# One block for the projections and the first attention of a two-layer transformer kernel: the first item loaded by GpSimd, later stages' weights and blanks spread behind items 3 to 15

## The chip, the cores and the metric

The kernel runs on one core of one Trainium2 chip. The metric is the device time in microseconds (us) of one execution. The kernel before takes 1457.2 us (median of three runs, 1456.6 to 1459.31).

## The reference, cut to what matters

```python
x = x + attention(layernorm(x), ctx, ctx, pad_mask, mask, L0 weights, 16 heads)     # heads of 16
x = x + moe(layernorm(x), 64 experts, top 4)
x = x + attention(layernorm(x), ctx, ctx, L1 weights, 16 heads)                     # heads of 64
x = x + moe(layernorm(x), 8 experts, top 1)
# first attention, x and ctx of shape (4, 512, 256), float32:
q = (query @ w_q + b_q).reshape(B, S, n_heads, d_k).transpose(0, 2, 1, 3)
k = (key @ w_k + b_k).reshape(B, S, n_heads, d_k).transpose(0, 2, 1, 3)
v = (value @ w_v + b_v).reshape(B, S, n_heads, d_k).transpose(0, 2, 1, 3)
scores = jnp.einsum('bhqd,bhkd->bhqk', q, k) / jnp.sqrt(jnp.float32(d_k))
scores = scores + padding_mask + lookahead_mask
out = jnp.einsum('bhqk,bhkd->bhqd', jax.nn.softmax(scores, axis=-1), v)
```

The change touches only the first line: its projections (q, k, v) and its attention up to the product with v. They fill the first 328 us of the profile.

## The kernel before

Five engines run programs of their own and wait for each other on semaphores: PE (TensorE), DVE (VectorE), ACT (ScalarE), POOL (GpSimd) and SP (SyncE, which issues transfers). The program is a row of blocks; at the end of a block every engine waits for all others before it goes on.

**Projections** (`project_stage`, L131 to L381, one block). For each of the four images b, PE turns the context (L216) and the normalized x (L223) and computes keys (L234), values (L243) and queries (L256). ACT adds the biases and writes each of q and k twice, in float32 and in bfloat16 (L288, L289, L302, L304). DVE splits the float32 value into three bfloat16 parts (`split`, L349 to L353) and writes the values with their bias into `vp` (L373). SP saves all of it to device memory: keys (L183, signal `k_saved`), four transfers of values (L187, `v_saved`), queries (L192, `q_saved`), in this order for each image. At the end SP waits until all of these have landed (L195). POOL waits for the last split of the keys and then adds mask and padding into `maskb` (L205, four instructions).

**First attention** (`masked_attention_stage`, L400 to L572, the next block). The work is 16 items, four heads of one image each, n = 4 * image + quad; an item is 16 units of 128 queries by 512 keys, u = 0 to 255. One unit is: a score matmul on PE (L497); DVE adds the mask, negates and takes the minimum (L542, `lifted`); POOL subtracts the row's maximum (L485, `shifted`); PE turns the block, four transposes (L505, four units behind the scores, LAG_T); ACT takes the exponential (L565). Three PSUM banks hold scores (SB) and three hold turned blocks (TB). After an item's 16 units PE multiplies with v in two parts of 16 matmuls (L518, at u = 21 and u = 28 counted from the item's start), ACT copies the result (L572), PE turns it (L528) and DVE divides (L549, L551).

SP's order in this block is written out by hand: item 0 (12 transfers of queries and keys, L450, and one of values, L454), five small loads for the next stage (L457 to L461), then item n = 1 to 15, each when the scores of item n - 2 are done; behind item 1 two weights of the second layer (L467), and behind each of items 1 to 12 three of the 36 transfers that fill scratch rows with blanks for the experts' stages (L469). POOL fills the blanks' sources first (L475, L476), and adds the masks of the next image at units 16, 20, 24 and 28 of each image but the last (L483).

Of the kernel before, what the change touches and what calls it, by code (L numbers as in the profile page):

```python
# [5 lines left out]
P = 128  # L6
# [123 lines left out]
def project_stage(nc, c, io, d):  # L130

    with ExitStack() as ctx:
# [4 lines left out]
        w = {n: st.sb(n, [P, KD, D]) for n in "qkv"}  # L137
        bcol = {n: st.sb("bcol" + n, [P, KD]) for n in "qk"}
        bq4 = st.sb("bq4", [P, KD])
        bv = st.sb("bv", [P, D])  # L140
        x, c4 = [st.sb(f"x{b}", [P, NT, D]) for b in range(B)], st.sb("c4", [P, NT, D])
        xT = st.sb("xT", [P, KD, S])
        q1, k1, rest = st.sb("q1", [P, KD, S]), st.sb("k1", [P, KD, S]), [st.sb(f"rest_{n}", [P, KD, S]) for n in "kq"]
        qp, kp = st.sb("qp", [P, 3, KD, S], BF16), st.sb("kp", [P, 3, KD, S], BF16)
        vp = st.sb("vp", [P, NT, HEADS, PAD0])
        TILES = B * NT
        stats, mv = st.sb("stats", [P, TILES, 6]), st.sb("mv", [P, TILES, 2])
        var, half, rstd = (st.sb(n, [P, TILES]) for n in ("var", "half", "rstd"))
        tx, tc, pq, pk = ([st.ps(f"{n}{k}") for k in range(KD)] for n in ("tx", "tc", "pq", "pk"))
        s_x = [s[f"x_in{b}"] for b in range(B)]  # L150

        with nc.Block() as block:
            @block.sync
            def _(sp):
                def load_x(b):
                    sp.dma_start(x[b][:, :, :], io["x"][b].rearrange("(t p) f -> p t f", p=P)).then_inc(s_x[b], 16)

                def load_c(b):
                    if b >= 1:
                        sp.wait_ge(s["turned_c"], b)  # L160
                    sp.dma_start(c4[:, :, :], io["ctx_1024"][b].rearrange("(t p) f -> p t f", p=P)).then_inc(s["c_in"], 16)

                def load_w(name):
                    sp.dma_start(w[name][:, :, :], io[f"L0_xattn_w_{name}"].rearrange("(k p) f -> p k f", p=P)).then_inc(s[f"w{name}_in"], 16)

                load_c(0)
                load_x(0)
                load_w("k")
                with nc.allow_non_contiguous_dma(reason="256 biases as columns"):
                    for name in "qk":  # L170
                        sp.dma_start(bcol[name][:, :], io[f"L0_xattn_b_{name}"].rearrange("(k p) -> p k", p=P)).then_inc(s["bias_qk"], 16)
                load_w("v")
                load_w("q")
                for b in range(1, B):
                    load_x(b)
                sp.dma_start(bv[:, :], io["L0_xattn_b_v"].rearrange("(a f) -> a f", a=1).to_broadcast([P, D])).then_inc(s["bias_v"], 16)
                load_c(1)
                sp.dma_start(mask[:, :, :], io["mask_1x1xSxS2_fk0"].rearrange("x y (t p) s -> p (x y t) s", p=P)).then_inc(s["mask_in"], 16)
                for b in range(B):
                    sp.dma_start(pad[:, b, :], io["mask_Bx1x1xS2_ff0"][b, 0].to_broadcast([P, S])).then_inc(s["mask_in"], 16)  # L180
                for b in range(B):
                    sp.wait_ge(s["k_split"], b + 1)
                    sp.dma_start(d["kp"][b].rearrange("j (k p) s -> p (j k) s", p=P),  # L183
                                 kp[:, :, :, :].rearrange("p j k s -> p (j k) s")).then_inc(s["k_saved"], 16)
                    sp.wait_ge(s["v_out"], NT * b + NT)
                    for q in range(QUADS):
                        sp.dma_start(d["v0"][b, q].rearrange("(t p) f -> p t f", p=P),  # L187
                                     vp[:, :, 4 * q:4 * q + 4, :].rearrange("p t h f -> p t (h f)")).then_inc(s["v_saved"], 16)
                    if b + 2 < B:
                        load_c(b + 2)  # L190
# [6 lines left out]
            @block.gpsimd  # L197
            def _(pool):
                nc.gpsimd.memset(vp[:, :, :, :].rearrange("p t h f -> p (t h f)"), 0.0).then_inc(s["blank"], 1)
                pool.wait_ge(s["blank"], 1)  # L200
                nc.gpsimd.memset(vp[:, :, :, DH0:DH0 + 1].rearrange("p t h f -> p (t h) f"), 1.0).then_inc(s["blank"], 1)
                pool.wait_ge(s["mask_in"], 16 * (B + 1))
                pool.wait_ge(s["k_split"], B)
                for t in range(NT):
                    nc.gpsimd.tensor_tensor(maskb[:, t, :], mask[:, t, :], pad[:, 0, :], ALU.add).then_inc(s["mask_made"], 1)  # L205
                pool.wait_ge(s["mask_made"], NT)

            @block.tensor
            def _(pe):
                def turn_c(b):  # L210
                    pe.wait_ge(s["c_in"], b * 16 + 16)
                    if b >= 1:
                        pe.wait_ge(s["v_out"], NT * b)
                    for k in range(KD):
                        for t in range(NT):
                            last = nc.tensor.transpose(tc[k][:, t * P:(t + 1) * P], c4[:, t, k * P:(k + 1) * P], c["ident"][:, :])  # L216
                    last.then_inc(s["turned_c"], 1)

                def turn_x(b):
                    pe.wait_ge(s["scaled"], b + 1)  # L220
                    for k in range(KD):
                        for t in range(NT):
                            last = nc.tensor.transpose(tx[k][:, t * P:(t + 1) * P], x[b][:, t, k * P:(k + 1) * P], c["ident"][:, :])  # L223
                    last.then_inc(s["turned_x"], 1)

                def keys(b):
                    if b == 0:
                        pe.wait_ge(s["wk_in"], 16)
                    pe.wait_ge(s["cT_out"], KD * b + KD)
                    if b >= 1:  # L230
                        pe.wait_ge(s["k_out"], 2 * KD * b)
                    for m in range(KD):
                        for k in range(KD):
                            last = nc.tensor.matmul(pk[m][:, :], w["k"][:, k, m * P:(m + 1) * P], c["ctx"][:, b, k, :],  # L234
                                                    start=k == 0, stop=k == KD - 1)
                        last.then_inc(s["k_mm"], 1)

                def values(b):
                    if b == 0:
                        pe.wait_ge(s["wv_in"], 16)  # L240
# [20 lines left out]
                for b in range(B):  # L261
# [6 lines left out]
                    if b + 1 < B:  # L268
                        turn_c(b + 1)
# [1667 lines left out]
```

## Time and profile before

| | |
|---|---|
| median of three runs | 1457.2 us |
| the profiled execution | 1456.43 us |
| its span in the trace | 1454.7 us |
| busy: PE, DVE, ACT, POOL | 1380.1, 776.9, 657.1, 549.2 us |
| the block of projections | 2.5 to about 73 us |
| the block of the first attention | about 73 to 328 us |

How to read it: the span is what the trace covers; the execution is 1.7 us longer. An engine's busy time counts no waits. In a timeline a row gives the start, the duration, the engine, the line, what is written from what, and in brackets how long the engine stood idle before it and who released it. SPq rows are the issuing of a transfer, not its flight. A "landing" is the time from the issue to the semaphore of the receiver.

### The profile page before, as it was taken

What the parts mean: (1) busy time and instruction counts of PE and PEld (TensorE: products, weight loads), DVE (VectorE), ACT (ScalarE), POOL (GpSimd) and SP (SyncE); (2) the same over time, 40 slices, a digit from 0 to 9 for tenths busy, and PEclk for the clock granted to TensorE, in tenths of its full rate; (3) what the DMA queues carried; (4) which work ended last, traced back from release to release, by engine and by line L of the source; (5) the groups of instructions that cost most, each with busy time, mean ns of one, the idle gap of its engine ahead of it and who ended that gap; (6) DMA issues with size and microseconds to landing.
All of it is one profiled execution on the core that took longest, in us unless ns stands there. A gap on an engine that the chain in (4) does not pass through costs nothing. (4 is left out here: it accounts for less than half of the span.)

```text
span 1454.7 us, 23046 instructions
## 1 busy us (share of the span) xinstructions
PE 1380.1 (95%) x7248; PEld 911.0 (63%) x7248; DVE 776.9 (53%) x2162; ACT 657.1 (45%) x1443; POOL 549.2 (38%) x719
## 2 busy tenths in 40 slices
PE   7779999999996999998899999999999999999997
PEld 4446676667765777776444444444444677667886
DVE  7657777767821333332577677677656386521111
ACT  3446666653332323322467666666666212332221
POOL 0177878750772000004546636634344101222111
PEclk9979999999998999999999999999999999999999
DMA  7776555513765888987612122110110342112440
GB/s 256 231 225 205 157 194 170 168 30 115 260 244 186 283 283 277 286 281 264 235 66 88 58 73 73 60 58 30 41 48 1 68 165 73 40 50 73 150 168 25
DMA packets 176501, 209.31 MB, mean 144 GB/s; under 512 B 25285, under 2 KB 149993, under 8 KB 176400
## 3 DMA queue, kind: packets, MB, share of 16 engines
q1 hardware_dynamic: 141328, 153.93, 33.4%
q10 hardware_dynamic: 26624, 33.56, 6.4%
q0 software_dynamic: 8448, 20.55, 4.2%
q8 instruction: 53, 0.87, 0.2%
q14 instruction: 48, 0.39, 0.1%
HBM read 125.57 MB, written 84.97 MB: 145 GB/s over the span
## 5 line engine op out<-in xcount | busy, mean ns | idle before, releaser
L1224 POOL TENSOR_SCALAR a_prob<-a_prob,a_recip 128x512 f32<-128x512 f32 x256 | 174.7, 695 | 207.0 <-DVE a_recip L1357 206.5
L1425 ACT ACTIVATE a_prob<-a_ps_s,a_nmax 128x512 f32<-128x512 f32 x256 | 174.2, 686 | 88.2 <-DVE a_nmax L1352 80.5
L565 ACT ACTIVATE a_pT<-a_ps_t 128x512 f32<-128x512 f32 x256 | 150.3, 601 | 101.5 <-PE a_ps_t L505 92.2
L485 POOL TENSOR_SCALAR a_low<-a_low,a_nmax 128x512 f32<-128x512 f32 x256 | 173.9, 701 | 57.0 <-DVE a_nmax L542 57.0
L1352 DVE TENSOR_REDUCE a_nmax<-a_ps_s 128x1 f32<-128x512 f32 x256 | 163.6, 681 | 47.4 <-PE a_ps_s L1270 47.2
L1279 PEld LDWEIGHTS a_ps_t<-c_ident,a_prob 128*128 128x128 f32 x1024 | 109.6, 140 | 100.8 <-issue 61.6
L505 PE MATMUL a_ps_t<-c_ident,a_low 128*128 128x128 f32 x1024 | 155.1, 274 | 1.1 <-POOL a_low L485 1.1
L505 PEld LDWEIGHTS a_ps_t<-c_ident,a_low 128*128 128x128 f32 x1024 | 129.1, 142 | 24.7 <-POOL a_low L485 3.0
L1279 PE MATMUL a_ps_t<-c_ident,a_prob 128*128 128x128 f32 x1024 | 140.1, 280 | 1.8 <-POOL a_prob L1224 0.9
L1061 DVE COPY e_xT<-e_ps_x 128x512 f32<-128x512 f32 x64 | 44.2, 691 | 176.2 <-PE e_ps_x L977 176.2
L1366 DVE COPY a_pT<-a_ps_t 128x512 f32<-128x512 f32 x128 | 88.3, 690 | 82.5 <-PE a_ps_t L1279 82.1
L988 PE MATMUL e_ps_h<-e_xT,e_w 128*128 128x256 f32 x512 | 128.8, 395 | 2.9 <-issue 1.7
L1270 PE MATMUL a_ps_s<-a_kT,a_qT 64*128 64x512 f32 x512 | 127.5, 615 | 2.3 <-ACT a_prob L1425 1.6
L1310 PE MATMUL a_ps_o<-a_pT,a_v 128*64 128x512 f32 x512 | 123.8, 605 | 1.3 <-ACT late_o L1445 1.3
L497 PE MATMUL a_ps_s<-a_ks,a_qs 96*128 96x512 bf16 x256 | 99.2, 390 | 18.9 <-DMA a_ks<-scratch_kp 18.9
L988 PEld LDWEIGHTS e_ps_h<-e_xT,e_w 128*128 128x128 f32 x512 | 93.1, 192 | 34.7 <-DVE e_xT L1061 13.4
L542 DVE CUSTOM_DVE_ANT_0 a_low<-a_ps_s,c_maskb 128x512 f32<-128x512 f32 x128 | 84.1, 690 | 43.1 <-PE a_ps_s L497 42.9
L1208 POOL DMA_INDIRECT late_o<-scratch_y,c_slots x16 | 15.6, 977 | 226.4 <-POOLq L1898 221.8
L542 DVE CUSTOM_DVE_ANT_0 a_low<-a_ps_s,a_maskb 128x512 f32<-128x512 f32 x128 | 84.1, 690 | 30.7 <-PE a_ps_s L497 30.7
L1435 ACT COPY a_pT<-a_ps_t 128x512 f32<-128x512 f32 x128 | 75.0, 586 | 45.8 <-PE a_ps_t L1279 45.7
L772 POOL DMA_INDIRECT scratch_xe<-r_xn,r_slot_write x64 | 64.1, 1002 | 62.5 <-DVE r_slot_write L644 43.9
L1270 PEld LDWEIGHTS a_ps_s<-a_kT,a_qT 64*128 64x128 f32 x512 | 44.0, 186 | 53.7 <-issue 48.3
(282 smaller groups left out, 2139.8 us busy)
## 6 DMA issues: line engine op xcount, KB each, us to landing
scratch_xe<-a_blank SPq DMA_DIRECT2D x36, 512.0 KB, 4.6
e_w<-in_L_ffn_w SPq DMA_DIRECT2D x64, 256.0 KB, 2.8
e_rows<-scratch_xe SPq DMA_DIRECT2D x64, 256.0 KB, 4.1
scratch_y<-e_y ACTq DMA_DIRECT2D x64, 256.0 KB, 4.0
e_w<-in_L_ffn_w SPq DMA_DIRECT2D x64, 128.0 KB, 3.4
a_kT<-scratch_kT SPq DMA_DIRECT2D x16, 512.0 KB, 3.6
a_v<-scratch_v SPq DMA_DIRECT2D x16, 512.0 KB, 4.4
a_qs<-scratch_qp SPq DMA_DIRECT2D x96, 64.0 KB, 3.1
```

What stands on the lines that cost most here:

```text
L485: nc.gpsimd.tensor_scalar(low[u % LOW][:, :], low[u % LOW][:, :], -1.0, nmax[:, u:u + 1], ALU.mult, ALU.add).then_inc(s["shifted"], 1)
L497: nc.tensor.matmul(ps_s[u % SB][:, :], qs[n % 2][:, h, t * P:(t + 1) * P], ks[n % 2][:, h, :], start=True, stop=True).then_inc(s["scores"], 1)
L505: op = nc.tensor.transpose(ps_t[w % TB][:, k * P:(k + 1) * P], low[w % LOW][:, k * P:(k + 1) * P], c["ident"][:, :])
L542: nc.vector.tensor_tensor_reduce(out=low[u % LOW][:, :], in0=ps_s[u % SB][:, :], in1=maskb[b % 2][:, t, :], scale=-1.0, scalar=3.0e38, op0 ...
L565: nc.scalar.activation(pT[n % 2][h][:, :, t * P:(t + 1) * P], ps_t[w % TB][:, :].rearrange("p (k s) -> p k s", k=NT), ACT.Exp).then_inc(s[ ...
L988: last = nc.tensor.matmul(ps_h[i % 2][:, m * CAP0:(m + 1) * CAP0], w1[i][:, k, m * I0:(m + 1) * I0], xT[i % 2][:, k, :], start=k == 0, sto ...
L1224: nc.gpsimd.tensor_scalar(prob[w % PROBS][:, h, :], prob[w % PROBS][:, h, :], recip[:, 2 * w + h:2 * w + h + 1], 1.0, ALU.mult, ALU.mult). ...
L1270: nc.tensor.matmul(ps_s[u % 2][h][:, :], qT[n % 2][rows_h, a, t * P:(t + 1) * P], kT[n % 2][rows_h, a, :], start=True, stop=True).then_inc ...
L1279: op = nc.tensor.transpose(ps_t[h][:, k * P:(k + 1) * P], prob[w % PROBS][:, h, k * P:(k + 1) * P], c["ident"][:, :])
L1310: op = nc.tensor.matmul(ps_o[h * DH1:(h + 1) * DH1, :], v[n % 3][:, k, head * DH1:(head + 1) * DH1], pT[pair % 2][:, h, k, :], start=k == ...
L1352: nc.vector.tensor_reduce(nmax[:, 2 * u + h:2 * u + h + 1], ps_s[u % 2][h][:, :], AX, ALU.max, negate=True).then_inc(s["maxed"], 1)
L1425: nc.scalar.activation(prob[u % PROBS][:, h, :], ps_s[u % 2][h][:, :], ACT.Exp, bias=nmax[:, 2 * u + h:2 * u + h + 1], accum_out=total[:, ...
```

## The change

Both stages now return functions that write engine programs, and one block holds both. There is no wait of all engines between them; each hand-over is a semaphore.

- POOL, in place of waiting for the last split of the keys, waits until image 0's keys, values and queries are saved, issues item 0's 13 transfers itself, and then adds the masks.
- SP issues item 1 behind image 2's queries and ahead of image 3's keys and values. Image 3's queries are saved behind item 2's queries and keys. The next stage's small loads stand behind item 3, the two weights behind items 4 and 5, the blanks four each behind items 6 to 14.
- PE leaves image 3's queries out of the projections and computes them behind the first three score matmuls. DVE splits them at units 21 and 28.
- POOL adds the next image's masks at units 44, 48, 52 and 56 in place of 16 to 28.
- ACT waits at unit 16 until all keys and values are saved and at unit 28 for the split of image 3's queries, since its buffers `pT` now share memory with the projections' buffers. The PSUM banks are dealt in another order. Buffers of the attention that are needed early are allocated ahead of the projections.

```diff
     def programs(block):
...
                     if b + 2 < B:
                         load_c(b + 2)
+                if b < B - 1:
                     sp.wait_ge(s["q_split"], b + 1)
                     sp.dma_start(d["qp"][b].rearrange("j (k p) s -> p (j k) s", p=P),
                                  qp[:, :, :, :].rearrange("p j k s -> p (j k) s")).then_inc(s["q_saved"], 16)
-                for n, count in (("k_saved", B), ("q_saved", B), ("v_saved", QUADS * B)):
-                    sp.wait_ge(s[n], 16 * count)
+                if b == 2:
+                    load_queries_and_keys(sp, c, d, 1)
+                    load_values(sp, c, d, 1)
...
                 pool.wait_ge(s["mask_in"], 16 * (B + 1))
-                pool.wait_ge(s["k_split"], B)
+            for n, count in (("k_saved", 1), ("v_saved", QUADS), ("q_saved", 1)):
+                pool.wait_ge(s[n], 16 * count)
+            load_queries_and_keys(pool, c, d, 0)
+            load_values(pool, c, d, 0)
                 for t in range(NT):
                     nc.gpsimd.tensor_tensor(maskb[:, t, :], mask[:, t, :], pad[:, 0, :], ALU.add).then_inc(s["mask_made"], 1)
-                pool.wait_ge(s["mask_made"], NT)
...
+                if b < B - 1:
                     dve.wait_ge(s["q_out"], 2 * KD * (b + 1))
                     split(q1, qp, rest[1]).then_inc(s["q_split"], 1)
...
+                load_queries_and_keys(sp, c, d, n)
+                if n == 2:
+                    sp.wait_ge(early["q_split"], B)
+                    sp.dma_start(d["qp"][B - 1].rearrange("j (k p) s -> p (j k) s", p=P),
+                                 last["parts"][:, :, :, :].rearrange("p j k s -> p (j k) s")).then_inc(early["q_saved"], 16)
                         sp.wait_ge(s["pv"], n - 1)
+                load_values(sp, c, d, n)
...
-                    for block, filled in blanks[3 * n - 3:3 * n]:
+                if n >= 6:
+                    for block, filled in blanks[4 * n - 24:4 * n - 20]:
                         sp.dma_start(block, filled[:, :]).then_inc(s["blank_out"], 16)
...
+            pe.wait_ge(early["xT_out"], KD * B)
+            pe.wait_ge(early["q_out"], 2 * KD * (B - 1))
+            pe.wait_ge(early["k_out"], 2 * KD * B)
                 for u in range(UNITS + LAG_N + NU):
+                if u == SB:
+                    for m in range(KD):
+                        last_queries(m)
                     if u < UNITS:
                         n, h, t = u // NU, u % NU // NT, u % NT
-                        if u % NU == 0:
-                            pe.wait_ge(s_in[n % 2], (n // 2 + 1) * (LOADS * 16))
+                    if u == 0:
+                        pe.wait_ge(s["in_first"], LOADS * 16)
+                    elif u % NU == 0:
+                        pe.wait_ge(s_in[n % 2], (n + 1) // 2 * (LOADS * 16))
...
+                    if w == NU:
+                        act.wait_ge(early["v_saved"], 16 * QUADS * B)
+                        act.wait_ge(early["k_saved"], 16 * B)
+                    if w == NU + 3 * NT:
+                        act.wait_ge(early["q_split"], B)
...
-            for stage in (project_stage, masked_attention_stage):
-                stage(nc, c, io, d)
+                project, early, last = project_stage(nc, c, io, d)
+                attention = masked_attention_stage(nc, c, io, d, early, last)
+                with nc.Block() as block:
+                    project(block)
+                    attention(block)
```

POOL's program where the two stages meet, before (`pj` is the projections' prefix, `a0` and `a` the attention's):

```order
L201 MEMSET pj_vp 128x64 [waits pj_blank]
L205 TENSOR_TENSOR c_maskb<-c_mask,c_pad 128x512 [waits pj_k_split,pj_mask_in]
L205 TENSOR_TENSOR c_maskb<-c_mask,c_pad 128x512 x3
L152 UNCONDITIONAL_BRANCH [waits pj_mask_made]
L473 UNCONDITIONAL_BRANCH [waits barrier_Pool_Activation_PE_DVE_SP_gather]
L475 MEMSET a_blank 128x1024
L476 MEMSET a_skipped 128x1032
L485 TENSOR_SCALAR a_low<-a_low,a_nmax 128x512 [waits a0_lifted] x16
```

and now (the pair of a_qs and a_ks stands there six times):

```order
L210 MEMSET pj_vp 128x64 [waits pj_blank]
L419 DMA a_qs<-scratch_qp 16x4x512 [waits pj_v_saved,pj_q_saved,pj_k_saved,pj_mask_in]
L419 DMA a_ks<-scratch_kp 16x4x512
...
L426 DMA a_v<-scratch_v 128x4x128
L217 TENSOR_TENSOR c_maskb<-c_mask,c_pad 128x512 x4
L503 UNCONDITIONAL_BRANCH
L505 MEMSET a_blank 128x1024
L506 MEMSET a_skipped 128x1032
L517 TENSOR_SCALAR a_low<-a_low,a_nmax 128x512 [waits a0_lifted] x44
```

Thirteen transfers stand ahead of the masks and the two memsets, and the wait of all engines is gone.

PE's program at the end of image 3 and the beginning of the attention, as it is now (the four queries rows of `pq` stood at the end of the projections before, ahead of the wait of all engines):

```order
L254 MATMUL pj_ps_tc1<-pj_v,c_ctx 128x256 x4
L520 UNCONDITIONAL_BRANCH
L543 MATMUL a0_ps_s0<-a0_ks0,a0_qs0 128x512 [waits pj_k_out,a0_in_first,pj_q_out,pj_xT_out]
L543 MATMUL a0_ps_s1<-a0_ks0,a0_qs0 128x512
L543 MATMUL a0_ps_s2<-a0_ks0,a0_qs0 128x512
L524 MATMUL pj_ps_pq0<-pj_xT,pj_q 128x512 x2
L524 MATMUL pj_ps_pq1<-pj_xT,pj_q 128x512 x2
L543 MATMUL a0_ps_s0<-a0_ks0,a0_qs0 128x512 [waits a0_lifted]
L543 MATMUL a0_ps_s1<-a0_ks0,a0_qs0 128x512 [waits a0_lifted]
L551 MATMUL a0_ps_t0<-c_ident,a0_low0 128x128 [waits a0_shifted]
```

The queries of image 3 now lie between the third and the fourth score matmul.

SP's program from image 2's queries to the end of the projections, as it is now (again six pairs of a_qs and a_ks):

```order
L200 DMA scratch_qp<-pj_qp 128x6x512 [waits pj_q_split]
L419 DMA a_qs<-scratch_qp 16x4x512
L419 DMA a_ks<-scratch_kp 16x4x512
...
L426 DMA a_v<-scratch_v 128x4x128
L190 DMA scratch_kp<-pj_kp 128x6x512 [waits pj_k_split]
L194 DMA scratch_v<-pj_vp 128x4x128 [waits pj_v_out]
L194 DMA scratch_v<-pj_vp 128x4x128 x3
L467 UNCONDITIONAL_BRANCH
```

Item 1's 13 transfers stand ahead of the last keys and values.

## Rows read from the trace of the kernel before

**Rows 1.** The timeline of PE where the two stages meet
```profile
56.60 3.62 PE L243 MATMUL pj_ps_tc<-pj_v,c_ctx 128*128 128x256 f32 x16
60.05 3.60 PE L256 MATMUL pj_ps_pq<-pj_xT,pj_q 128*128 128x512 f32 x8
81.41 2.62 PE L497 MATMUL a_ps_s<-a_ks,a_qs 96*128 96x512 bf16 x5 [17.76 <-DMA a_ks<-scratch_kp]
83.83 1.06 PE L505 MATMUL a_ps_t<-c_ident,a_low 128*128 128x128 f32 x4
...
89.33 0.38 PE L497 MATMUL a_ps_s<-a_ks,a_qs 96*128 96x512 bf16 x1
89.56 0.60 PE L505 MATMUL a_ps_t<-c_ident,a_low 128*128 128x128 f32 x4
89.99 0.38 PE L497 MATMUL a_ps_s<-a_ks,a_qs 96*128 96x512 bf16 x1
...
94.61 0.39 PE L497 MATMUL a_ps_s<-a_ks,a_qs 96*128 96x512 bf16 x1 [1.17 <-DMA a_ks<-scratch_kp]
...
98.66 1.92 PE L518 MATMUL a_ps_o<-a_pT,a_v 128*32 128x512 f32 x16
```
**Rows 2.** Stretches: window, length, busy us (count) by engine, PEclk, DMA share, GB/s
```profile
20.00:25.00 5.00, 3.63 (x14) 1.63 (x13) 4.62 (x22) 2.99 (x5) 0.00 (x0) 1.00 0.77 268
25.00:31.00 6.00, 5.33 (x9) 2.26 (x10) 5.02 (x17) 1.88 (x4) 0.00 (x0) 0.72 0.98 276
...
45.00:60.00 15.00, 14.76 (x61) 9.87 (x60) 11.16 (x17) 7.55 (x14) 0.00 (x0) 1.00 0.68 212
81.00:88.00 7.00, 6.58 (x24) 4.16 (x25) 4.76 (x15) 1.71 (x3) 4.64 (x7) 0.54 0.92 243
109.50:124.00 14.50, 14.50 (x115) 9.91 (x113) 10.68 (x33) 9.38 (x17) 10.69 (x17) 1.00 0.53 175
```
**Rows 3.** SP's timeline: issues of image 0's queries, image 2's queries and item 0
```profile
32.25 0.36 SPq L192 DMA_DIRECT2D scratch_qp<-pj_qp  x1
...
57.52 0.36 SPq L192 DMA_DIRECT2D scratch_qp<-pj_qp  x1
...
62.05 3.33 SPq L187 DMA_DIRECT2D scratch_v<-pj_vp  x4
68.96 0.36 SPq L192 DMA_DIRECT2D scratch_qp<-pj_qp  x1
73.14 0.33 SPq L450 DMA_DIRECT2D a_qs<-scratch_qp  x1
...
79.08 0.43 SPq L454 DMA_DIRECT2D a_v<-scratch_v  x1
```
**Rows 4.** Transfers: tile, queue, count, size, median us from issue to landing
```profile
scratch_qp<-pj_qp SPq DMA_DIRECT2D x4, 768.0 KB, 3.7
a_ks<-scratch_kp SPq DMA_DIRECT2D x96, 64.0 KB, 3.0
```
**Rows 5.** POOL's timeline: masks, memsets, and indirect transfers of the next stage
```profile
60.85 4.93 POOL L205 TENSOR_TENSOR c_maskb<-c_mask,c_pad 128x512 f32<-128x512 f32 x4 [56.33 <-DVE pj_kp L353]
73.14 0.95 POOL L475 MEMSET a_blank<- 128x1024 f32 x1 [7.35 <-POOLq L152]
...
366.71 0.98 POOL L772 DMA_INDIRECT scratch_xe<-r_xn,r_slot_write  x1 [0.30 <-issue]
```
**Rows 6.** DVE's timeline from image 2's queries to the attention's first unit
```profile
54.20 1.23 DVE L349 TENSOR_TENSOR pj_rest_q<-pj_q,pj_qp 128x1024 f32<-128x1024 f32 x1 [3.40 <-ACT pj_qp L304]
...
60.62 1.41 DVE L373 TENSOR_TENSOR pj_vp<-pj_ps_tc,pj_bv 128x256 f32<-128x256 f32 x4
64.98 1.88 DVE L349 TENSOR_TENSOR pj_rest_q<-pj_q,pj_qp 128x1024 f32<-128x1024 f32 x1 [2.96 <-ACT pj_qp L304]
66.94 0.69 DVE L351 CAST pj_qp<-pj_rest_q 128x1024 bf16<-128x1024 f32 x1
...
82.06 0.69 DVE L542 CUSTOM_DVE_ANT_0 a_low<-a_ps_s,c_maskb 128x512 f32<-128x512 f32 x1 [13.12 <-PE a_ps_s L497]
```

More of the change, by code:

```diff
@@ new lines, in project_stage @@
+        bcol = {n: st.sb("bcol" + n, [P, KD]) for n in "qk"}
+        bq4, bv = st.sb("bq4", [P, KD]), st.sb("bv", [P, D])
+        st.sb("between", [P, 586])
+        q1, rest_q = st.sb("q1", [P, KD, S]), st.sb("rest_q", [P, KD, S])
+        qp = st.sb("qp", [P, 3, KD, S], BF16)
+        w = {"k": wk, "v": wv, "q": wq}
+        rest = [rest_k, rest_q]
+        tx, pk, tc, pq = ([st.ps(f"{n}{k}") for k in range(KD)] for n in ("tx", "pk", "tc", "pq"))
+        s_x = [s[f"x_in{b}"] for b in range(B)]
@@ L309, in _ @@
-            @block.vector
-            def _(dve):
-                v = nc.vector
-                def statistics(first, last):
-                    for i in range(first * NT, last * NT):
-                        if i % NT == 0:
-                            dve.wait_ge(s_x[i // NT], 16)
-                        v.bn_stats(stats[:, i, :], x[i // NT][:, i % NT, :])
-                    v.drain()
-                def deviations(first, last):
-                    tiles = range(first * NT, last * NT)
-                    some = slice(first * NT, last * NT)
-                    for i in tiles:
-                        v.bn_aggr(mv[:, i, :], stats[:, i, :])
+        @block.scalar
@@ new lines, in _, with statistics, deviations @@
+        @block.vector
+        def _(dve):
+            v = nc.vector
+            def statistics(first, last):
+                for i in range(first * NT, last * NT):
+                    if i % NT == 0:
+                        dve.wait_ge(s_x[i // NT], 16)
+                    v.bn_stats(stats[:, i, :], x[i // NT][:, i % NT, :])
+                v.drain()
+            def deviations(first, last):
+                tiles = range(first * NT, last * NT)
+                some = slice(first * NT, last * NT)
+                for i in tiles:
+                    v.bn_aggr(mv[:, i, :], stats[:, i, :])
+                v.drain()
+                v.tensor_scalar(var[:, some], mv[:, some, 1], 1e-5, None, ALU.add)
+                v.drain()
+                v.tensor_scalar(rstd[:, some].bitcast(I32), var[:, some].bitcast(I32), -0.5, float(0x5F3759DF), ALU.mult, ALU.add)
+                v.drain()
+                for _ in range(3):
+                    v.tensor_tensor(half[:, some], rstd[:, some], rstd[:, some], ALU.mult)
+                    v.drain()
+                    v.tensor_tensor(half[:, some], half[:, some], var[:, some], ALU.mult)
@@ new lines, in scale, with split @@
+            def scale(b):
+                for t in range(NT):
+                    i = b * NT + t
+                    last = v.tensor_scalar(x[b][:, t, :], x[b][:, t, :], mv[:, i, 0:1], rstd[:, i:i + 1], ALU.subtract, ALU.mult)
+                last.then_inc(s["scaled"], 1)
+            def split(src, parts, rest):
+                v.tensor_tensor(rest[:, :, :], src[:, :, :], parts[:, 0], ALU.subtract)
+                v.drain()
+                v.tensor_copy(parts[:, 1], rest[:, :, :])
+                v.drain()
+                return v.tensor_tensor(parts[:, 2], rest[:, :, :], parts[:, 1], ALU.subtract)
@@ L380, in _ @@
                     dve.wait_ge(s["q_out"], 2 * KD * (b + 1))
                     split(q1, qp, rest[1]).then_inc(s["q_split"], 1)
+    return programs, s, dict(w=w["q"], xT=xT, banks=pq, whole=q1, parts=qp, rest=rest_q)
 NU = 4 * NT
@@ L575 @@
+    return programs
 class Router:
```

648 lines of the change are left out of this document (327 added, 321 removed).

## Prediction

> **What bounds the kernel now.** I read the busy times first: PE is busy for 1380.1 us of the 1454.7 us span, so only a stretch where PE stands still, or runs on a low clock, can give much. The timeline of PE shows the longest such stretch, and it is where the two stages meet: image 3's queries start at 60.05 and take 3.60, and the first score matmul comes at 81.41, after 17.76 us of idleness that a transfer of keys ended [rows 1]. SP's timeline says why [rows 3]: the last queries are issued at 68.96, land 3.7 us later [rows 4], all engines meet, and item 0's thirteen transfers are issued from 73.14 to 79.51. The table of stretches adds a second cost: from 81 to 88 PE has a granted clock of 0.54, near the lower of its two levels (1.2 GHz), after the idle time, and 1.00 (2.4 GHz) in the steady attention [rows 2]. A third is the wait of 1.17 us at 94.61, where item 1 begins before its keys have landed [rows 1]. Later, from 109.5 to 124, PE is busy for all of 14.50 us [rows 2]; nothing that SP's transfers do there is waited for.
>
> **The stall, the clock and item 1.** I build the new time of one event, the first score matmul of item 1 (unit 16), which stands at 94.61. PE ends the values of image 3 at 60.05, where its queries began. At full clock a score takes 0.23 before the transposes start, four transposes 0.43, a unit 0.66 (89.33, 89.56, 89.99) [rows 1]. Three scores: 60.05 + 0.7 = 60.75. The queries that are moved in: 3.45 net of their pipelined end, 64.2. The score of unit 3: 64.43. Units 4 to 15, 12 x 0.66 = 7.9: unit 16 stands at 72.3. That is 22.3 us earlier. The same from its parts: 17.76 of idleness; 1.17 of waiting; and 3.2 for the low clock, since 81.41 to 94.61 is 13.2 us, less 1.17, against 4 x 0.23 + 7.9 = 8.8 at full clock: 22.1. All of it is on the path that sets the end, since PE is busy from there on; PE's work itself doesn't change. For the steady part of the attention and all later stages I take no change.
>
> **Does item 0 arrive in time?** POOL may start when image 0's queries have landed: 32.25 + 3.7 = 36.0 [rows 3, 4]. A direct transfer issued by POOL is not in the trace. The nearest row is its indirect transfer of 128 rows, 0.98 with 0.30 before it, 1.28 in all [rows 5]; a load of queries or keys has 64 rows of 1 KB, the one of values 512 pieces. From below SP's 0.49 for each (73.14 to 79.51, by 13) is the bound [rows 3], from above I double the indirect one, 2.56. I take 1.28, the row of the same engine: 13 x 1.28 = 16.6, so the last issue ends at 52.6 and lands by 56 at 3.0 [rows 4]. PE wants it at 60.05, slack 4. At 2.56 it would end at 69.3.
>
> **Do the masks arrive?** Behind the transfers stand four mask additions, 4.93, and two memsets of about 0.95 [rows 5]: 52.6 + 4.9 + 1.9 = 59.4. DVE wants the first mask after its last values, 60.62 + 1.41 = 62.0 [rows 6]; POOL's first subtraction can start at 62.0 + 0.7 = 62.7. Slack 3.3 if nothing slows POOL. DVE itself has little slack: unit 0 is lifted at 62.7 and subtracted (about 0.7) by 63.5, and PE wants the latter for its first transposes at 64.65, so 1.1 is left.
>
> **The collision, the one cost I put into the sum.** In the profile before, one DVE instruction overlapped a mask addition on POOL: image 3's first subtraction, at 64.98, took 1.88 where the one at 54.20 took 1.23; the masks ended at 65.78 [rows 5, 6]. So an overlap cost DVE 0.65. The Trainium skill (SBUF — State Buffer, Who interferes with whom) says that VectorE with two inputs in SBUF and GpSimd reading there exclude each other for a whole instruction; the trace agrees, 1.88 being 1.23 and about the rest of the mask. Now the masks run from 52.6 to 57.5 and DVE starts its subtraction at 54.20, then is busy without a gap until 62.0, so up to three mask additions fall on it. Bounds: nothing, if POOL is done before 54.2; 3 x 1.23 = 3.7, less 1.1 of slack = 2.6. I take three times the measured 0.65, less the slack, 2.0 - 1.1 = 0.9.
>
> **The other edits.** The split of image 3's queries on DVE, 1.23 + 0.69 behind unit 21 and 1.23 behind unit 28 [rows 6], lies beside the two parts of the product with v, 1.92 each on PE [rows 1], in which DVE has no unit to do: nothing, at most 1. ACT's four activations of those queries lie between PE's queries and its fourth turned block: nothing. Saves of image 3's keys and values wait for item 1's loads: SP issues those from 57.9 for 13 x 0.49 = 6.4, then keys (0.36) and values (3.33 for four [rows 3]) until 68.0, landing by 71.7. ACT wants them at unit 16 turned, 72.3 + 4 x 0.66 + 0.5 = 75.4: slack 3.7, nothing. Item 1's loads land by 67.3, wanted at 72.3. Blanks and weights were hidden behind busy PE in items 1 to 12 and are so in items 3 to 14, with an item of 14.5 us between loads: nothing either way; the masks' new units likewise, up to 0.4.
>
> **The sum.** 1456.43 of the profiled execution less 22.3 plus 0.9 = 1435.0. The median stands 0.8 above the profiled execution, so **1435.8 us**, 21.4 less than 1457.2. A measurement of this kernel can tell about 0.2%, 2.9 us, from no change.
>
> **Rivals.** (a) The collision is whole and PE falls to its low clock in the wait. For it: between 20 and 25 PE stood still for 1.37 of 5 us and then had a granted clock of 0.72 [rows 2]. Price: 2.6 for the wait and up to 3.2 for the clock over item 0, so 1434.9 + 5.8 = 1440.7; anything between is possible. Chance 0.22.
>
> (b) GpSimd gets to issue only while DVE stands still. From 45 to 60 DVE is busy for 11.16 of 15 [rows 2], so a quarter of the time is free: from 36 to 62 POOL would do 6.7 of its 23.4 us (16.6 + 4.9 + 1.9); the rest, 16.7, begins at 62 and ends at 78.7. The first turned block then comes at 79.5 against 83.83 now [rows 1], a gain of 4.3 and the 1.17: 1451.7. Against it: 128-row transfers of POOL take 0.98 beside a working DVE. The Trainium skill has this rule (SBUF — State Buffer, SBUF: two separate sides): GpSimd can't write descriptors while VectorE runs in a mode that takes both ports. The same page's measured figure, 3.1 us for a starved transfer, would as an estimate put the last issue at 76.3, the first turned block at 83.9, and the kernel within about 1 us of where it is. Chance 0.05.
>
> (c) Slower: each of POOL's transfers costs far more than an indirect one. The point from which that decides is where 36.0 + 13 c + 6.8 + 0.7 passes 83.83 + 1.17, at c = 3.2 us. At 5 us the first turned block comes at 108.5, and the kernel takes 1457.2 + 108.5 - 85.0 = 1481. No row of the trace comes near 3.2 for an issue; none excludes it. Chance 0.02.
>
> (d) A new wait on ACT at unit 16, if the saved values land late in a crowded queue. At twice 3.7 they land at 68.0 + 7.4 = 75.4, just in time; from there each us costs PE one. At three times 3.7 they land at 79.1, which costs 3.7: 1439.5. For it: item 0's and item 1's loads fly in the same stretch as the saves; against it: the DMA share from 45 to 60 is 0.68 [rows 2]. Chance 0.06.
>
> (e) The change doesn't remove the stall, because some hand-over still waits for the last save: the order of instructions shows PE waiting there only for item 0 and for ACT's copies of projections that PE had done long before. Chance 0.01.
>
> The forecast has the remaining 0.64. The range reaches down to the full 22.3 and the runs' own spread, 1434, and up to all of (a), 1441; (b), (c) and parts of (a) and (d) lie outside. Faster by over 2.9 us: forecast, (a), (b), (d), 0.97 less a little for the unknown, 0.96; same 0.02; slower 0.02.
>
> **What would show it.** In the changed profile PE's gap before its first score should be below 1 us, with a granted clock near 1.00 from 60 to 75; item 1 should start at 72 to 74; POOL's thirteen issues should lie between 36 and 53 at about 1.3 each; DVE's last values should end at 62 to 65; the attention should end 20 to 22 us earlier and every later stage keep its length. The prediction is wrong if the first score waits for a transfer, if POOL's issues are longer than 2 us, if the transposes wait for POOL's subtraction by more than 3 us, or if the gain at unit 16 is lost again before 305.

## The result and the profile after

| | before | changed |
|---|---|---|
| median, first comparison | 1456.9 us (1455.42 to 1459.31, 4 runs) | 1445.01 us (1442.92 to 1446.55, 4 runs) |
| ratio, 95% interval | | 0.9923 [0.9899, 0.9946] |
| median, second comparison (after_again, below) | 1456.74 us (11 runs) | 1446.84 us (6 runs), 0.9922 [0.9905, 0.994] |
| span in the trace, granted clock | 1454.7 us, 0.982 | 1441.1 us, 0.987 |

The change is faster by 11.9 us; 21.4 were forecast, and the time lies outside the range (1434.0 to 1441.0). One count told above was wrong too: the blanks are 40 transfers, not 36. The kernel before issues three behind each of items 1 to 13 and the last behind item 14; the changed one issues four behind each of items 6 to 15.

The timeline of POOL in the changed kernel:

```profile
36.64 0.76 POOL L419 DMA_DIRECT2D a_qs<-scratch_qp  x1 [32.11 <-DMA scratch_qp<-pj_qp]
37.40 0.57 POOL L419 DMA_DIRECT2D a_ks<-scratch_kp  x1
...
42.47 0.52 POOL L419 DMA_DIRECT2D a_ks<-scratch_kp  x1
42.98 0.80 POOL L426 DMA_DIRECT2D a_v<-scratch_v  x1
43.77 7.87 POOL L217 TENSOR_TENSOR c_maskb<-c_mask,c_pad 128x512 f32<-128x512 f32 x4
```

POOL starts where the prediction put it (36.0), but a transfer takes it about half a microsecond (the first 0.76, the wide one of values 0.80), not 1.28, so the masks begin at 43.77 and not at 52.6. They take 7.87 us; they took 4.93 [rows 5]. The timeline of DVE in the same stretch shows what they collide with:

```profile
41.53 1.22 DVE L360 TENSOR_TENSOR pj_rest_q<-pj_q,pj_qp 128x1024 f32<-128x1024 f32 x1 [3.38 <-ACT pj_qp L315]
42.83 1.61 DVE L362 CAST pj_qp<-pj_rest_q 128x1024 bf16<-128x1024 f32 x1
44.51 2.14 DVE L364 TENSOR_TENSOR pj_qp<-pj_rest_q,pj_qp 128x1024 bf16<-128x1024 f32 x1
46.57 2.29 DVE L360 TENSOR_TENSOR pj_rest_k<-pj_k,pj_kp 128x1024 f32<-128x1024 f32 x1
48.93 1.60 DVE L362 CAST pj_kp<-pj_rest_k 128x1024 bf16<-128x1024 f32 x1
50.60 2.12 DVE L364 TENSOR_TENSOR pj_kp<-pj_rest_k,pj_kp 128x1024 bf16<-128x1024 f32 x1
52.65 1.40 DVE L384 TENSOR_TENSOR pj_vp<-pj_ps_tc,pj_bv 128x256 f32<-128x256 f32 x4
...
60.55 1.22 DVE L360 TENSOR_TENSOR pj_rest_q<-pj_q,pj_qp 128x1024 f32<-128x1024 f32 x1 [5.20 <-ACT pj_qp L315]
61.84 0.69 DVE L362 CAST pj_qp<-pj_rest_q 128x1024 bf16<-128x1024 f32 x1
```

These are the splits of image 1's queries and image 2's keys. The prediction had the masks beside the next ones, of image 2's queries and image 3's keys. Alone a subtraction takes 1.22 and a cast 0.69 (60.55, 61.84); from 42.83 on they take 2.12 to 2.29 and about 1.60. Behind them stand image 2's values (52.65), for which PE waits, since the next context is turned into the same PSUM banks. The timeline of PE:

```profile
47.38 1.88 PE L267 MATMUL pj_ps_pq<-pj_xT,pj_q 128*128 128x512 f32 x4
54.20 1.94 PE L227 MATMUL pj_ps_tc<-c_ident,pj_c 128*128 128x128 f32 x8 [4.94 <-DVE pj_vp L384]
55.93 3.28 PE L267 MATMUL pj_ps_pq<-pj_xT,pj_q 128*128 128x512 f32 x4
...
63.35 3.62 PE L254 MATMUL pj_ps_tc<-pj_v,c_ctx 128*128 128x256 f32 x16
66.81 0.81 PE L543 MATMUL a_ps_s<-a_ks,a_qs 96*128 96x512 bf16 x3
67.46 3.60 PE L524 MATMUL pj_ps_pq<-pj_xT,pj_q 128*128 128x512 f32 x8
...
79.00 0.38 PE L543 MATMUL a_ps_s<-a_ks,a_qs 96*128 96x512 bf16 x1
```

The stall at the seam is gone: values, three scores and image 3's queries follow each other, and unit 16 (79.00) has no wait. But PE now stands still for 4.94 us at 54.20, and runs slowly behind it: the four query matmuls of the same shape take 3.28 at 55.93 and took 1.88 at 47.38. So unit 16 comes at 79.00, 15.6 us earlier than before, and not at 72.3. Stretches of the changed kernel (window, length, busy time and count of PE, PEld, DVE, ACT, POOL, granted clock, DMA share, GB/s), and as the last line one of the kernel before, from the end of its attention:

```profile
48.00:67.00 19.00, 14.06 (x48) 8.68 (x48) 13.21 (x17) 6.99 (x12) 5.42 (x4) 0.82 0.57 184
67.00:83.00 16.00, 16.00 (x102) 11.97 (x100) 15.00 (x48) 12.37 (x21) 12.83 (x20) 1.00 0.91 208
83.00:311.00 228.00, 225.18 (x1760) 152.80 (x1758) 166.89 (x503) 145.71 (x255) 176.08 (x249) 1.00 0.57 175
311.00:330.00 19.00, 16.02 (x69) 12.19 (x64) 8.82 (x35) 3.90 (x7) 0.00 (x0) 0.82 0.22 69
...
326.00:345.00 19.00, 16.10 (x83) 13.12 (x84) 11.69 (x41) 5.04 (x10) 0.00 (x0) 1.00 0.20 70
```

In the kernel before, the granted clock was low behind the stall, from 81 to 88 [rows 2]; now it is low behind the new wait, before 67. Inside the attention the split of image 3's queries shows, on DVE and then on PE:

```profile
83.33 2.74 DVE L598 TENSOR_TENSOR pj_rest_q<-pj_q,pj_qp 128x1024 f32<-128x1024 f32 x1
86.14 0.69 DVE L600 CAST pj_qp<-pj_rest_q 128x1024 bf16<-128x1024 f32 x1
```
```profile
87.78 0.39 PE L543 MATMUL a_ps_s<-a_ks,a_qs 96*128 96x512 bf16 x1 [0.73 <-DVE a_nmax L593]
```

The subtraction, alone 1.22, takes 2.74 beside POOL's row subtractions, and PE waits for the unit behind the split. A table of milestones, each the start of a PE matmul in the one profiled execution of each kernel (us, and the difference to the kernel before), tells where the rest goes:

| | first product with v | last product with v | first matmul of experts | span |
|---|---|---|---|---|
| before | 98.66 | 325.32 | 451.2 | 1454.7 |
| changed | 83.05 (-15.6) | 310.84 (-14.5) | 439.1 (-12.1) | 1441.1 (-13.6) |
| changed, again | 84.38 (-14.3) | 312.17 (-13.2) | 440.3 (-10.9) | 1444.0 (-10.7) |

Where the attention ends, 14.5 us are gained. The next stage gives 2.4 of them back: its granted clock from 311 to 330 is 0.82, and was 1.00 from 326 to 345, the like stretch of the kernel before (the last two lines above). Later stages take or give a few microseconds more in the same way.

### The profile page after: what moved, and what is told of

Read it like the earlier page. It is cut to its first block and busy times, and to the rows that moved or that the text cites. A ratio compares the mean times of both kernels' runs of the same rounds, so it can differ in the third digit from the quotient of the medians.

```text
span 1441.1 us, 23048 instructions
## 1 busy us (share of the span) xinstructions
PE 1379.6 (96%) x7248; PEld 911.9 (63%) x7248; DVE 781.2 (54%) x2162; ACT 656.3 (46%) x1443; POOL 557.9 (39%) x732
```

## The experiments

Two theories were tried against each other. **Collision:** the stall is removed as forecast, and what is missing was lost because the masks, early by 9 us, run beside splits that PE waits for, and PE's clock falls behind that wait. **GpSimd's transfers:** loads issued by POOL, or item 0's flights beside the saves, cost something themselves. Each time below stands beside the kernel before on the same chip in the same comparison.

**1. masks_in_gap: the masks after image 2's values.** One line ahead of the additions:

```diff
             load_values(pool, c, d, 0)
+            pool.wait_ge(s["v_out"], NT * 3)
             for t in range(NT):
```

> The changed kernel with one wait added on GpSimd: the four mask additions start only when image 2's values are written (about 49.5 us), where VectorE then has its idle time of 3.4 us. Theory (collision: the masks and VectorE's splits of image 2 exclude each other, and PE waits for those splits): VectorE's splits go back to 1.23 and 0.69 us, PE's wait of 4.9 us before image 3's context and the low clock behind it vanish, item 1 starts at 72 to 73.5 in place of 79.0, and the kernel takes 1437 to 1439.5 us. Rival 1 (GpSimd's 13 transfers are what slows VectorE or the transfers): item 1 stays at 77 to 79 and the kernel at 1444 to 1446. Rival 2 (the gain is lost again behind the attention whatever its start): item 1 early, yet 1443 or more.

Measured: 1438.83 us (1431.48 to 1441.3, 6 runs), ratio 0.9872 [0.9842, 0.9902]. Timelines of POOL, DVE and PE in it:

```profile
42.99 0.87 POOL L427 DMA_DIRECT2D a_v<-scratch_v  x1
49.46 5.19 POOL L218 TENSOR_TENSOR c_maskb<-c_mask,c_pad 128x512 f32<-128x512 f32 x4 [5.61 <-DVE pj_vp L385]
```
```profile
42.85 0.69 DVE L363 CAST pj_qp<-pj_rest_q 128x1024 bf16<-128x1024 f32 x1
43.62 1.22 DVE L365 TENSOR_TENSOR pj_qp<-pj_rest_q,pj_qp 128x1024 bf16<-128x1024 f32 x1
...
47.97 1.41 DVE L385 TENSOR_TENSOR pj_vp<-pj_ps_tc,pj_bv 128x256 f32<-128x256 f32 x4
49.30 4.23 DVE L356 TENSOR_SCALAR pj_x<-pj_x,pj_mv,pj_rstd 128x256 f32<-128x256 f32 x4
```
```profile
49.52 1.06 PE L228 MATMUL pj_ps_tc<-c_ident,pj_c 128*128 128x128 f32 x8 [0.23 <-DVE pj_vp L385]
50.42 1.88 PE L268 MATMUL pj_ps_pq<-pj_xT,pj_q 128*128 128x512 f32 x4
...
72.21 0.38 PE L544 MATMUL a_ps_s<-a_ks,a_qs 96*128 96x512 bf16 x1
```

The transfers are as before and only the masks moved. The splits have their old length, PE's wait is 0.23, the full clock stays, and unit 16 comes at 72.21; 72.3 was forecast. The masks still overlap a DVE instruction, the scaling of the next x (4.23, where the changed kernel has 1.36 for the same four), and nobody waits for that one in time to notice. Against the changed kernel unit 16 gains 79.00 - 72.21 = 6.8: 54.20 - 49.52 = 4.7 of wait and 2.1 of clock. That all of the 4.7 comes from the masks alone does not follow from this run; experiments 3 and 4 divide it.

**2. masks_twice: the additions made twice.** The second set has a place of its own behind the first.

```diff
+            for t in range(NT):
+                nc.gpsimd.tensor_tensor(maskb[:, t, :], mask[:, t, :], pad[:, 0, :], ALU.add).then_inc(s["extra"], 1)
+            pool.wait_ge(s["extra"], NT)
             for t in range(NT):
```

> The changed kernel with the four mask additions done twice in the same place, eight instead of four. Collision theory: each addition beside a busy VectorE costs that engine about 1 us, so VectorE's work of image 2 and 3 ends 3 to 5 us later still, item 1 starts at 82 to 85 and the kernel takes 1448 to 1451 us. Rival (the transfers are the cause, the masks lie in idle time of GpSimd): no change against the changed kernel, 1444 to 1446.

Measured: 1444.82 us (5 runs), 0.9915 [0.9885, 0.9945]: no slower than the changed kernel. The expectation missed, and POOL's timeline shows why:

```profile
43.78 7.89 POOL L217 TENSOR_TENSOR c_maskb<-c_mask,c_pad 128x512 f32<-128x512 f32 x4
51.75 5.91 POOL L220 TENSOR_TENSOR c_maskb<-c_mask,c_pad 128x512 f32<-128x512 f32 x4
```

The second four start at 51.75, when DVE has its last split of image 2's keys nearly behind it; what they stretch is the scaling of x, for which nobody waits, and they end at 57.7, ahead of image 3's split. A mask addition costs the kernel something only beside a DVE instruction that is waited for.

**3. sp_loads_masks_same: SP issues item 0, the masks stay early.**

```diff
+                if b == 1:
+                    for n, count in (("k_saved", 1), ("v_saved", QUADS), ("q_saved", 1)):
+                        sp.wait_ge(s[n], 16 * count)
+                    load_queries_and_keys(sp, c, d, 0)
+                    load_values(sp, c, d, 0)
...
-            for n, count in (("k_saved", 1), ("v_saved", QUADS), ("q_saved", 1)):
-                pool.wait_ge(s[n], 16 * count)
-            load_queries_and_keys(pool, c, d, 0)
-            load_values(pool, c, d, 0)
+            pool.wait_ge(s["k_out"], 2 * KD * 2 + 2)
```

> The changed kernel with item 0's 13 transfers issued by SyncE behind image 3's context load instead of by GpSimd; the masks stay at about 43 us, by a wait for the first half of image 2's keys. Collision theory: VectorE's splits of image 2 last 1.6 to 2.3 us as in the changed kernel, PE waits 4 to 5 us, and the time is that of the changed kernel, 1443.5 to 1446.5. Rival (GpSimd's transfers cause the loss): the loss vanishes, item 1 at 72 to 74, 1437 to 1439. A side effect of up to 1 us may come from image 2's saves, which stand behind the loads on SyncE.

Measured: 1444.16 us (5 runs), 0.9911 [0.9883, 0.9939]. The time stays within the noise, without a single transfer on POOL, so the loss is not owed to those transfers in the main. PE waits for the same values:

```profile
53.37 1.94 PE L229 MATMUL pj_ps_tc<-c_ident,pj_c 128*128 128x128 f32 x8 [4.03 <-DVE pj_vp L386]
```

DVE's rows and three of the four mask additions, each by itself, show how the two engines meet:

```profile
42.91 0.69 DVE L364 CAST pj_qp<-pj_rest_q 128x1024 bf16<-128x1024 f32 x1
43.67 2.14 DVE L366 TENSOR_TENSOR pj_qp<-pj_rest_q,pj_qp 128x1024 bf16<-128x1024 f32 x1
45.74 2.28 DVE L362 TENSOR_TENSOR pj_rest_k<-pj_k,pj_kp 128x1024 f32<-128x1024 f32 x1
```
```profile
43.03 1.70 POOL L219 TENSOR_TENSOR c_maskb<-c_mask,c_pad 128x512 f32<-128x512 f32 x1 [38.50 <-ACT pj_kp L302]
44.69 2.25 POOL L219 TENSOR_TENSOR c_maskb<-c_mask,c_pad 128x512 f32<-128x512 f32 x1
46.90 2.25 POOL L219 TENSOR_TENSOR c_maskb<-c_mask,c_pad 128x512 f32<-128x512 f32 x1
```

The first addition ends at 44.73, the subtraction from 43.67 ends 1.08 later, the second addition 1.13 after that, and the next subtraction again 1.08 later: they take turns, a whole instruction at a time.

One thing differs from the changed kernel. The cast at 42.91 keeps its 0.69, where the cast at 42.83 took 1.61, so PE's wait is 4.03 and not 4.94, and unit 16 comes at 77.52, 1.5 us earlier. By the records the cast at 42.83 overlaps POOL's transfer of values, up to 43.78, and would have ended before the first addition began. Transfers without masks behind them (experiment 1) and masks without transfers ahead of them (here and in experiment 4) both leave this cast at 0.69. So 0.9 us of the 4.7 needs both; what holds the cast is not shown.

**4. before_masks_early: the collision alone.** The kernel before, its masks moved from behind the last split of the keys to the middle of image 2:

```diff
-                pool.wait_ge(s["k_split"], B)
+                pool.wait_ge(s["k_out"], 2 * KD * 2 + 2)
```

> The kernel before with one edit: GpSimd's masks wait for the first half of image 2's keys (about 43 us) and not for the last split of the keys. Collision theory: VectorE's splits of image 2 stretch, PE waits 4 to 5 us more before image 3's context, part of it at the low clock behind, and everything after is later: 1461.5 to 1464.5 us against 1456.9. Rival: the masks are free wherever GpSimd idles, 1456 to 1458.

Measured: 1460.71 us (10 runs), 1.0031 [1.001, 1.0053], slower, somewhat below what was expected. PE has the wait of experiment 3, with a low clock behind it (its four query matmuls take 3.62 at 55.01, and 1.88 at 47.37), though nothing else of the change is there:

```profile
53.27 1.94 PE L216 MATMUL pj_ps_tc<-c_ident,pj_c 128*128 128x128 f32 x8 [4.03 <-DVE pj_vp L373]
```

The first and last products with v come 5.3 us late in its trace. That is the price of the masks' collision alone: 3.8 of wait (4.03 less the 0.24 that PE waits there in the kernel before) and 1.5 behind it. Later stages give that back where their low-clock stretches fall otherwise (3.4 left at the end of the second attention, 0.0 in the span), which is why the single span shows nothing and ten runs are needed.

**5. sp_loads_gap: item 0 by SP, masks in the gap.** The edit of experiment 3, with the wait of experiment 1 ahead of the masks.

> Both edits: item 0's transfers issued by SyncE behind image 3's context load, and the masks on GpSimd in VectorE's idle time behind image 2's values. If only the place of the masks matters, this is the time of masks_in_gap, 1437 to 1440, with item 1 starting at 72 to 73.5. If issuing by GpSimd buys something (image 2's queries, keys and values are saved earlier), it is 1 to 3 us slower, by a wait of ScalarE for a saved buffer.

Measured: 1440.28 us (4 runs), 0.986 [0.9831, 0.9888]. It takes the collision away as masks_in_gap does, but its first product with v comes at 77.7, where masks_in_gap has it at 76.3. SP's thirteen issues stand ahead of its saves, and this has a price: the saves of image 1's queries are issued at 47.91 (44.87 in masks_in_gap), and the next user of that buffer waits for the like save of image 2. On ACT:

```profile
63.60 0.69 ACT L315 ACTIVATE pj_q<-pj_ps_pq,pj_bq 128x512 f32<-128x512 f32 x1 [3.97 <-DMA scratch_qp<-pj_qp]
```

So with the masks in the gap, loading item 0 by GpSimd is worth about 1.4 us in the trace over loading it by SP; with the masks early it was the other way, by the 1.5 us of experiment 3. The intervals of the two times overlap, so the times alone don't show it.

**6. queries_back: image 3's queries back in the projections.** Masks as in 1; PE, ACT and DVE do the last queries and their split ahead of the attention.

```diff
-                if b < B - 1:
-                    queries(b, 0)
-                    if b == 0:
-                        queries(b, 1)
-                    turn_c(b + 1)
-                    if b >= 1:
-                        queries(b, 1)
+                queries(b, 0)
+                if b == 0:
+                    queries(b, 1)
+                if b + 1 < B:
+                    turn_c(b + 1)
+                if b >= 1:
+                    queries(b, 1)
...
-                if u == LAG_V + NU - 1:
-                    dve.wait_ge(early["q_out"], 2 * KD * B)
...
```

> masks_in_gap with one part of the change undone: image 3's queries are computed and split inside the projections, before the attention's first unit. VectorE then splits them (3.2 us) from about 65.2 on, ahead of the first unit, so the first turned block comes at about 70 in place of 64.6, PE stands still for some 5 us and then runs at its low clock: item 1 starts at 77.5 to 81, the stall of 1.2 us at units 21 to 28 is gone, and the kernel takes 1442 to 1447 us. If the deferring of the queries were worth nothing, it would be 1437 to 1440.

Measured: 1442.32 us (4 runs), 0.9888 [0.9867, 0.9909]. What the move of the queries hides is seen on PE in this variant:

```profile
69.03 0.39 PE L541 MATMUL a_ps_s<-a_ks,a_qs 96*128 96x512 bf16 x1 [4.65 <-DVE a_nmax L591]
```

DVE splits from 65.06 to 68.3 while PE has no masked score, and the first product with v comes at 83.1 and not at 76.3. In return the attention itself loses 0.3 us against the kernel before where masks_in_gap and the changed kernel lose 1.2 and 1.1, so the split inside the attention costs about 0.9. Moving it is worth 6.8 - 0.9 = 5.9 us at the last product with v (-21.1 against -15.3).

**7. cast_later: the cast of the split at unit 28.** Masks as in 1; the first of DVE's two gaps gets less work, the second more.

```diff
                     nc.vector.tensor_tensor(last["rest"][:, :, :], last["whole"][:, :, :], last["parts"][:, 0], ALU.subtract)
-                    nc.vector.drain()
-                    nc.vector.tensor_copy(last["parts"][:, 1], last["rest"][:, :, :])
-                    nc.vector.drain()
                 if u == LAG_V + STEP_V + NU - 1:
+                    nc.vector.drain()
+                    nc.vector.tensor_copy(last["parts"][:, 1], last["rest"][:, :, :])
+                    nc.vector.drain()
```

> masks_in_gap with the cast of image 3's queries moved on VectorE from behind unit 21 to behind unit 28. The stall of PE between the first product with v and the last one is 1.2 us in masks_in_gap (22.4 ahead of the kernel before at the first, 21.1 at the last). Theory (the subtraction alone, stretched to 2.7 us by GpSimd's work, nearly fits beside the 1.9 us of the product; the cast behind it doesn't): the stall falls to 0.3 to 0.8, since the second product now covers two instructions. In the time this can't be told apart: 1436 to 1440. Rival (the stall comes from elsewhere, such as ScalarE's wait for the saves): it stays at 1.2.

Measured: 1436.1 us (4 runs), 0.9847 [0.9819, 0.9875]. The loss between first and last product with v falls from 1.2 to 0.6. DVE's timeline:

```profile
76.74 2.85 DVE L599 TENSOR_TENSOR pj_rest_q<-pj_q,pj_qp 128x1024 f32<-128x1024 f32 x1
83.95 0.94 DVE L602 CAST pj_qp<-pj_rest_q 128x1024 bf16<-128x1024 f32 x1
84.97 1.55 DVE L604 TENSOR_TENSOR pj_qp<-pj_rest_q,pj_qp 128x1024 bf16<-128x1024 f32 x1
```

**8. blanks_old: the blanks early again.** Masks as in 1, three blanks behind each item from item 3 on.

```diff
-                if n == 6:
+                if n == 3:
                     sp.wait_ge(s["blank_made"], 2)
-                if n >= 6:
-                    for block, filled in blanks[4 * n - 24:4 * n - 20]:
+                if n >= 3:
+                    for block, filled in blanks[3 * n - 9:3 * n - 6 if n < ITEMS - 1 else None]:
```

> masks_in_gap with the blanks three each behind items 3 to 15 in place of four each behind items 6 to 15. Theory (they lie beside a busy PE in either order): the last product with v stays within 0.3 us of masks_in_gap, 304.2, and the time at 1436 to 1440. If their place mattered, waits of PE for keys would appear behind items 3 to 5 and the last product would be later by 1 us or more.

Measured: 1438.34 us (4 runs), 0.9846 [0.9816, 0.9876]; the time is not to be told from masks_in_gap's. In the trace the attention loses 1.7 us more than in masks_in_gap, where at most 0.3 was expected. PE and SP there:

```profile
119.83 0.39 PE L544 MATMUL a_ps_s<-a_ks,a_qs 96*128 96x512 bf16 x1 [1.49 <-DMA a_ks<-scratch_kp]
```
```profile
103.79 3.66 SPq L500 DMA_DIRECT2D scratch_xe<-a_blank  x3
107.62 0.53 SPq L420 DMA_DIRECT2D a_qs<-scratch_qp  x1
```

Three blanks on top of item 3's small loads hold SP for 3.66 us, the next item's keys are issued that much later and land late, with the DMA share at 0.94 from 110 to 130 (0.67 in masks_in_gap). So the blanks' place is not free at item 3: put behind item 6, as the change has them, they cost nothing, and a lighter queue around item 3 is worth about 1.5 us.

**9. after_again and cast_later_again: the changed kernel and the best variant side by side.**

> The changed kernel as it is, beside its best variant on one chip. All theories: 11 to 13 us below the kernel before, near 1445; values of image 2 and the masks collide, PE's wait for the values' splits 4.9 us, first PV 15.6 us earlier than before.

> The changed kernel with the masks behind image 2's values and the second split of image 3's queries one unit group later. If the masks' collision and the low clock behind it are worth 6.7 us and the split another 0.6 us, it lies 6 to 9 us under the changed kernel of the same call, 18 to 21 under the kernel before, and the first PV starts 22.2 us earlier than before. If the gain seen in single calls came from where the low clock stretches of the later stages fell, the two differ by under 5 us.

Measured on one chip: the changed kernel 1446.84 us (1442.9 to 1449.78, 6 runs), 0.9922 [0.9905, 0.994]; cast_later 1436.36 us (1431.46 to 1438.76, 4 runs), 0.9857 [0.9838, 0.9876]. The best version lies 10.5 us below the changed kernel and 20.4 below the kernel before. That is 1.5 us more than was expected of the pair; the traces account for 8.5 of it up to the last product with v (312.17 against 303.63), and the rest lies in later stages that the edits don't touch, in their low-clock stretches (granted clock over the whole span 0.985 and 0.991 in these two traces).

The expectation for the changed kernel missed: it lies 9.9 us below the kernel before where 11 to 13 were expected, PE waits for the values not 4.9 but 6.72 us, and the first product with v comes 14.3 us earlier, not 15.6. Its DVE and PE rows:

```profile
42.85 1.61 DVE L362 CAST pj_qp<-pj_rest_q 128x1024 bf16<-128x1024 f32 x1
48.96 3.38 DVE L362 CAST pj_kp<-pj_rest_k 128x1024 bf16<-128x1024 f32 x1
56.00 1.94 PE L227 MATMUL pj_ps_tc<-c_ident,pj_c 128*128 128x128 f32 x8 [6.72 <-DVE pj_vp L384]
```

The same cast took 1.60 in the first trace. So the price of the same collision differs between executions of one kernel, by 1.8 us here; why the cast took so long this time is not shown.

## Why the prediction was wrong, point by point

- **The stall, the clock behind it and item 1's wait: right.** 17.76, 3.2 and 1.17 us went as described. In masks_in_gap, which takes only the collision away, unit 16 stands at 72.21 against the 72.3 worked out. Item 0 arrives in time and image 3's saves are not waited for at unit 16 (rivals b, c, d and e did not happen).
- **"Does item 0 arrive in time?": the step that failed.** "I take 1.28, the row of the same engine": a direct transfer took POOL 0.52 to 0.57 (the first 0.76), the wide one of values 0.80. The low end, SP's 0.49 for each, was the right neighbour. That alone looked harmless, as being earlier is never late; but it moved the masks from 52.6 to 43.77.
- **"The collision": placed wrong and priced too low.** The prediction had the masks beside the splits of image 2's queries and image 3's keys, with PE's slack behind them, at 0.9 us. They fell beside the splits one image earlier, behind which PE has hardly any slack (a wait of 0.23 without them). Per DVE instruction the price was 0.9 to 1.07 and not 0.65, for the row used was one that overlapped only the end of a mask addition; casts, not counted, pay too. In sp_loads_masks_same the stretch from the cast at 42.91 to the values at 51.82 is 8.91 us; the same DVE work alone takes 47.97 - 42.85 = 5.12 (masks_in_gap). So masks that take 4.93 alone [rows 5] make DVE 3.8 late, about four fifths of their own length. In the two traces of the changed kernel the same stretch takes 9.82 and 11.60 us, 4.7 and 6.5 late: 0.9 of this is the first cast (experiment 3), and in the second trace another 1.8 is the second cast (experiment 9). The Trainium skill (SBUF — State Buffer, Who interferes with whom) calls this an exclusive lock, in which the later instruction is blocked for the whole of the other; the turns of 1.08 and 1.13 us in experiment 3 agree. The two long casts are not worked out from it.
- **Rival (a), the whole collision with the low clock: this is what happened, larger.** It had 5.8 us at most; the masks alone cost 5.3 (experiment 4), and in the changed kernel it is 4.7 + 2.1 = 6.8 at unit 16 (experiment 1), 1.5 of it together with POOL's transfers.
- **The split at units 21 and 28, "nothing, at most 1": 0.9 us**, from experiment 6, and 1.1 to 1.2 in all between first and last product with v. The gap of DVE was really there, but the subtraction beside POOL's stream of row subtractions took 2.74 and not 1.23. Moving the cast to the second gap gives 0.6 back. What the remaining 0.3 is was not tried.
- **Blanks: nothing, right as placed.** The argument given, that they were hidden and so still are, was too weak: three items earlier they would have cost 1.7.
- **"For the steady part and all later stages I take no change": 2 to 3 us either way.** 22.3 - 6.8 - 1.1 = 14.4 is what the terms give at the end of the attention, and 14.5 was measured. From there the two traces of the changed kernel lose 0.9 and 2.4 us to the end. The same happens among variants that differ nowhere in these stages: cast_later's two traces are 0.1 us apart at the last product with v and 6.3 apart at the end, with granted clocks of 0.988 and 0.991. So a few microseconds of difference there come without any edit, and most likely from where the clock is low; the 0.9 and 2.4 are of that size, but that none of it is the change is not shown. Why it falls at the start of the route stage in one trace and not in another stays open.

## What to carry to other kernels

A step that gets cheaper or earlier than thought is also a risk: put the unknown price of work ahead of an instruction at both its ends and ask at each end what that instruction then runs beside. Where GpSimd adds in SBUF while VectorE subtracts, casts or scales there, plan with nearly the sum of their times and expect more in some executions, and put GpSimd's work behind VectorE's last instruction that is waited for; one semaphore wait on the right signal brought nearly half as much again as the change itself (6.8 us at unit 16, to the change's 15.6). Read a stage's gain at a milestone behind it in the trace, and only then in the total, whose clock scatter of a few microseconds is as large as the terms.

## What the runs showed of the hardware

- Direct transfers issued by GpSimd, 64 rows of 1 KB, take 0.52 to 0.57 us each (the first 0.76) and start 0.50 apart, also while VectorE runs a two-input subtraction (0.52 at 42.47, beside the one from 41.53). A cast beside an issue with no masks behind it kept its 0.69 (42.85 in masks_in_gap), and the issue took 0.87. The Trainium skill's rule (SBUF — State Buffer, SBUF: two separate sides), with its 3.1 us for a starved transfer, is for a VectorE mode that takes both ports. No issue here took so long, but which of these instructions ran in such a mode is not shown, so this is no test of it.
- A float32 to bfloat16 cast of 128x1024 on VectorE, 0.69 alone, takes 1.60 beside GpSimd's additions, and once 3.38; four `tensor_scalar` of 128x256, 1.36 alone, take 4.23; a two-input subtraction of 1.23 takes 2.74 to 2.85 beside GpSimd's `tensor_scalar` stream.
- Over the 37 runs of the kernel before that stand beside the variants the time falls by about 1.2 us for each 0.001 of mean granted clock, and the clock accounts for about four fifths of their scatter: most of it is how long the matmuls spend at the lower level.
